# Attention scores from a rounded fp32 piece and its remainder, two heads in one stack

## The chip, the cores and the metric

One core of a Trainium2 chip runs the whole program. The metric is device time in microseconds of one execution; three runs of the kernel before gave 535.3, 537.18 and 537.81 us, median 537.18.

## The reference

Input x is (4, 512, 256) in fp32. Each group of four columns is rotated by two angles of its batch. The result goes through one transformer block with adaptive layer norm: a scale and a shift per batch come from a sine embedding of the timestep and a matrix. Then

```
q, k, v = x Wq + bq, x Wk + bk, x Wv + bv       # 16 heads of 16
scores  = q k^T / 4 + attention_bias            # bias (4, 16, 512, 512), 67 MB in all
scores  = -inf where src_mask                   # mask (4, 1, 512, 512)
x       = x + softmax(scores) v Wo + bo
out     = x + gelu2(ln(x) W1 + b1) W2 + b2      # 1024 wide, gelu2(x) = x sigmoid(1.702 x)
```

All in fp32. The scores are large enough that they need more than one bf16 piece of q and k.

## The kernel before, in words

The engines run their own instruction lists, written out by hand, and meet only in semaphores; every DMA is issued by SyncE in one order. There are three phases: a prologue (rotation, layer norm, q, k and v of batch 0), four attention batches, and the feed-forward of all batches.

**q and k as terms.** TensorE makes q and k transposed, 128 channels (8 heads of 16) by 128 tokens a tile, four tiles a batch. `qk_full` holds one tile of both. It is split in three bf16 pieces in `parts`: ScalarE casts (`cast_first`, L605), the remainder is formed (`first_rest`, L370, into `qk_rest`), cast again (`cast_second`, L611), and the rest of that is formed (`second_rest`, L380). The remainders run on VectorE in the prologue and on GpSimd in the loop, between its mask additions.

A product over 16 channels would use 16 of 128 rows of TensorE. So each channel gets six rows, one for each pair of pieces in TERMS (L50), and one product over 96 rows sums all six. The rows are laid out by way of DRAM. `store_parts` (L354) writes each piece to the places of `term_rows` where it occurs. A batch has two sets of stores (i = 0 and 1: the first and the second eight heads), of six transfers each: three pieces of q and three of k. `stack` (L339) loads one group of four heads, q and k in one transfer each, into 96 rows of `stack_q` and `stack_k`; each has two places for groups, so the load for group g waits until the products of group g - 2 are done.

**A batch.** It has 64 units; unit u is one of 8 blocks, one of four heads and 128 of the queries. `qk` (L821) makes scores of 128 by 512 in a PSUM bank; for one head of the four (ON_PE) a second product adds the mask. VectorE adds the bias from `ring` and takes the row extreme (L1145), ScalarE exponentiates (L632), TensorE transposes (L842), VectorE or ScalarE copies to `probs`, and a block's 32 products with V (L853) follow. The projections of the next batch are spread over the units of the present one; `first_turn` (L778), at unit 11, is the first, and it needs x of the next batch scaled and shifted (L499, L505) by GpSimd.

**The bias.** It comes in 16 loads a batch of two halves of 512 KB, four loads of room in `ring`; GpSimd adds the mask to three of four halves (L493). `load_bias` (L411) waits until the units that used the room are summed.

**SyncE's order.** In batch b (L441), among the bias loads c = 4 to 19: `stack` of groups 2 and 3 after c = 6 and 10; the first set of stores for the next batch after c = 15, `stack` of its group 0 after c = 17, the second set after c = 18, and `stack` of its group 1 last, followed by the bias load c = 4 of the next batch. `stack` of group 0 waits for the first set of stores to have landed, that of groups 1 to 3 for both. Before batch 0 SyncE also waits for both sets (L439).

GpSimd's order puts `scale_x` behind the masks of c = 3 and `shift_x` behind those of c = 4.

Of the kernel before, what the change touches and what calls it, by code (L numbers as in the profile page):

```python
# [19 lines left out]
P = 128  # L20
# [29 lines left out]
TERMS = [(0, 1), (0, 0), (0, 2), (1, 0), (1, 1), (2, 0)]  # L50
# [3 lines left out]
MOVES = 2  # L54
# [3 lines left out]
for side in range(2):  # L58
    for part in range(3):
        at = [i for i, term in enumerate(TERMS) if term[side] == part]  # L60
        step = at[1] - at[0] if len(at) > 1 else 1
        assert at == list(range(at[0], at[-1] + 1, step))
        STORES.append((side, part, at[0], at[-1], step))
# [19 lines left out]
CAST_AT, REST_AT, CAST2_AT, REST2_AT = 2, 4, 5, 8  # L83
# [21 lines left out]
def rotate_then_attend_then_feed_forward(nc, x, theta, phi, timestep, bias, mask, w_ada, b_ada, wq, bq, wk, bk,  # L105
                                         wv, bv, wo, bo, w1, b1, w2, b2, g2, beta2, const, out):
    with ExitStack() as ctx:
# [6 lines left out]

        term_rows = nc.dram_tensor("term_rows", (4, P, len(TERMS), S), BF16, kind="Internal").ap()

# [13 lines left out]
        qk_rest = sb("qk_rest", [P, 2, 4, P])  # L130
# [41 lines left out]
        parts = sb("parts", [P, 3, 4, S], BF16, stack=attention)  # L172
        mask_add = sb("mask_add", [P, TILES, S], BF16, stack=attention)
        scores = sb("scores", [P, NSC, S], stack=attention)
        stack_q = sb("stack_q", [ROWS, 2, 4, S], BF16, stack=attention)
        stack_k = sb("stack_k", [ROWS, 2, 4, S], BF16, stack=attention)
# [41 lines left out]
        ready = sem("ready")  # L218
        angle_step = sem("angle_step")
# [25 lines left out]
        cast2 = sem("cast2")  # L245
        rest2 = sem("rest2")
# [92 lines left out]
        def stack(eng, b, g, first=False):  # L339
# [6 lines left out]
            for dst, m in ((stack_q, g // 2), (stack_k, 2 + g // 2)):  # L346
                eng.dma_start(dst[:, g % 2, :, :], term_rows[m, r:r + 64].rearrange("(h d) s n -> (d s) h n", h=4))\
                    .then_inc(stacked[g % 2], 16)
# [5 lines left out]
        def store_parts(eng, b, i):  # L354


            if i == 0:

                eng.wait_ge(rest2, NT * (b + 1))
                eng.wait_ge(cast2, NT * (b + 1))  # L360
# [3 lines left out]
            for side, part, lo, hi, step in STORES:  # L364
# [3 lines left out]
                              parts[:, part, m:m + 1, :].broadcast_to([P, n, S])).then_inc(stored, 16)  # L368

        def first_rest(eng, s, t):  # L370

            eng.wait_ge(qk_out, 2 * s + 2)
            eng.wait_ge(cast1, s + 1)
            if not isinstance(s, int) or s > 1:
                eng.wait_ge(cast2, s - 1)
                eng.wait_ge(rest2, s - 1)
            eng.tensor_tensor(qk_rest[:, t % 2, :, :], qk_full[:, t % 2, :, :], parts[:, 0, :, P * t:P * t + P], ALU.subtract)\  # L377
                .then_inc(rest1, 1)

        def second_rest(eng, s, t):  # L380

            eng.wait_ge(rest1, s + 1)
            eng.wait_ge(cast2, s + 1)
            eng.tensor_tensor(parts[:, 2, :, P * t:P * t + P], qk_rest[:, t % 2, :, :], parts[:, 1, :, P * t:P * t + P],
                              ALU.subtract).then_inc(rest2, 1)
# [3 lines left out]
        def _(sp):  # L389
# [37 lines left out]
            store_parts(sp, 0, 0)  # L427
            stack(sp, 0, 0, first=True)
# [47 lines left out]
        def _(pool):  # L476
            pool.memset(eps[:, :], EPS).then_inc(ready, 1)

            pool.memset(V[:, :, :, :], 0.0).then_inc(ready, 1)
# [42 lines left out]
            def batch(b, last):  # L522
                for c in range(2, LOADS + 2):
# [15 lines left out]
                    for t, at in enumerate(K_AT):  # L539
                        if not last:  # L540
                            if c == (at + REST_AT) // 4:
                                first_rest(pool, (b + 1) * NT + t, t)
                            if c == (at + REST2_AT) // 4:
                                second_rest(pool, (b + 1) * NT + t, t)
# [26 lines left out]
        def _(act):  # L571
# [39 lines left out]
            def cast_second(s, t):  # L611
                act.wait_ge(rest1, s + 1)
                act.activation(parts[:, 1, :, P * t:P * t + P], qk_rest[:, t % 2, :, :], ACT.Copy).then_inc(cast2, 1)

            for t in range(2):
                copy_xT(t, t, bank_of[t])
            for t in range(NT):
# [3 lines left out]
                cast_second(t, t)  # L621
# [39 lines left out]
            def batch(b, first, last):  # L661
                for u in range(UNITS):
# [19 lines left out]
                    if not last:  # L682
                        for t, at in enumerate(K_AT):
# [3 lines left out]
                            if u == at + CAST2_AT:  # L687
                                cast_second(s, t)
# [56 lines left out]
        def _(pe):  # L745
# [75 lines left out]
            def qk(b, u):  # L821
# [5 lines left out]
                mm = pe.matmul(s_bank(b, u)[:, :], stack_q[:, g % 2, j, P * q:P * q + P], stack_k[:, g % 2, j, :],  # L827
# [156 lines left out]
        def _(dve):  # L984
# [131 lines left out]
            for t in range(NT):  # L1116
# [3 lines left out]
                second_rest(dve, t, t)  # L1120
# [213 lines left out]
```

## Time and profile before

| | us |
|---|---|
| median of three runs | 537.18 |
| profiled execution | 535.94 |
| its span, first to last instruction | 534.2 |
| TensorE busy (matmul) | 449.3 |
| VectorE busy | 351.3 |
| ScalarE busy | 354.4 |
| GpSimd busy | 285.2 |

The profiled execution's own time is a little longer than its span, since the span runs from the first to the last instruction. Busy times overlap: they say how much an engine had to do and not what set the end. Matmuls are pipelined, so TensorE's busy time holds the tails of its instructions. The DMA engines were busy for 60.2% of the span and moved 102.59 MB, 67 MB of it the bias. The mean granted TensorE clock was 0.949 of full speed.

### The profile page before, as it was taken

How to read it: one execution, taken by the hardware profiler on the slowest of the kernel's cores; microseconds unless marked ns; L12 is line 12 of the kernel's file. 1: busy time of each engine (PE TensorE's matmuls, PEld its weight loads, DVE VectorE, ACT ScalarE, POOL GpSimd, SP SyncE). 2: the span in 40 equal slices, each digit the busy share in tenths (PEclk: the TensorE clock that was granted, in tenths of full speed). 3: DMA queues.
4: the chain of work that ended last, by engine and by line, in shares of the span. 5: the costliest groups of instructions: out<-in, count | busy, mean ns of one | idle time of the engine just before them, and what ended most of it. 6: DMA issues, size and time to landing. Idle time of an engine off the chain costs nothing.

```text
span 534.2 us, 10327 instructions
## 1 busy us (share of the span) xinstructions
PE 449.3 (84%) x3504; PEld 339.2 (64%) x3504; DVE 351.3 (66%) x965; ACT 354.4 (66%) x605; POOL 285.2 (53%) x239
## 2 busy tenths in 40 slices
PE   0682539999897999998579999888999789999997
PEld 0460326776555687665458776666766569887987
DVE  2669936668676576887547678877889746354451
ACT  2265566679778567898746689887999655536170
POOL 1005565389998427998760799948874040011020
PEclk9797578999979899999979999999999899999999
DMA  5907964776998657699846769999793200001011
GB/s 179 344 6 205 334 247 127 248 216 202 341 320 279 184 163 215 205 334 334 302 108 198 216 195 292 342 313 301 218 345 128 80 0 2 14 26 39 0 41 39
DMA packets 71889, 102.59 MB, mean 192 GB/s; under 512 B 5152, under 2 KB 38432, under 8 KB 71840
## 3 DMA queue, kind: packets, MB, share of 16 engines
q1 hardware_dynamic: 71840, 101.97, 60.2%
q8 instruction: 27, 0.44, 0.3%
q14 instruction: 22, 0.18, 0.1%
HBM read 87.27 MB, written 14.68 MB: 191 GB/s over the span
## 4 chain that ended last, share of the span: by engine, by line
PE 53%; POOL 15%; DMA 10%; DVE 7%; ACT 6%; issue 5%; SPq 3%; DVEq 0%; ACTq 0%; POOLq 0%
PE bank_t L842 11%; POOL ring L493 10%; PE bank_c L853 8%; PE bank_s L827 6%; DMA ring<-in_fside_Bx16xSxS 5%; PE bank_t L946 5%; PE bank_c L962 4%; PE bank_m L962 4%; PE bank_m L768 3%; PE bank_m L775 2%; DMA term_rows<-parts 2%; ACT scores L632 2%; PE bank_s L832 2%; DMA stack_k<-term_rows 2%; SPq L367 2%
## 5 line engine op out<-in xcount | busy, mean ns | idle before, releaser
L1145 DVE CUSTOM_DVE_ANT_0 scores<-bank_s,ring 128x512 f32<-128x512 f32 x256 | 170.0, 685 | 71.0 <-PE bank_s L832 37.9
L632 ACT ACTIVATE scores<-scores,row_low 128x512 f32<-128x512 f32 x256 | 178.8, 720 | 56.1 <-DVE row_low L1145 54.3
L493 POOL TENSOR_TENSOR ring<-ring,mask_add 128x1024 f32<-128x1024 f32 x96 | 206.4, 2150 | 0.0
L842 PE MATMUL bank_t<-cst,scores 128*128 128x128 f32 x1024 | 156.6, 276 | 5.1 <-ACT scores L632 2.6
L842 PEld LDWEIGHTS bank_t<-cst,scores 128*128 128x128 f32 x1024 | 127.7, 143 | 40.8 <-issue 8.5
L827 PE MATMUL bank_s<-stack_k,stack_q 96*128 96x512 bf16 x256 | 100.0, 393 | 26.7 <-issue 16.2
L641 ACT ACTIVATE probs<-bank_t 128x512 f32<-128x512 f32 x160 | 93.7, 586 | 13.9 <-PE bank_t L842 13.9
L853 PE MATMUL bank_c<-probs,V 128*32 128x256 f32 x1024 | 67.5, 408 | 3.0 <-DVE ctx_tok L1170 3.0
L1155 DVE COPY probs<-bank_t 128x512 f32<-128x512 f32 x96 | 65.9, 686 | 1.6 <-PE bank_t L842 1.3
L827 PEld LDWEIGHTS bank_s<-stack_k,stack_q 96*128 96x128 bf16 x256 | 25.1, 98 | 49.4 <-DVE row_low L1145 26.1
L490 POOL TENSOR_TENSOR pool_spare<-eps 128x1 f32<-128x1 f32 x96 | 20.0, 209 | 66.6 <-ACT mask_add L588 33.7
L1260 DVE TENSOR_TENSOR gT_parts<-g_now,gT_parts 128x512 fp32r<-128x512 f32 x32 | 23.7, 770 | 43.5 <-ACT gT_parts L710 43.3
L853 PEld LDWEIGHTS bank_c<-probs,V 128*32 128x32 f32 x1024 | 31.9, 116 | 28.6 <-issue 13.6
L561 POOL TENSOR_TENSOR yb<-X,b_row 128x1024 f32<-128x1024 f32 x4 | 10.4, 2596 | 70.0 <-DVE o_sb L1254 70.0
L377 POOL TENSOR_TENSOR qk_rest<-qk_full,parts 128x512 f32<-128x512 f32 x12 | 14.0, 1166 | 56.1 <-issue 49.6
L719 ACT ACTIVATE g_now<-bank_t,b_col 128x512 f32<-128x512 f32 x24 | 16.5, 692 | 38.4 <-PE bank_t L946 38.4
L946 PE MATMUL bank_t<-hT_parts,w_parts 128*128 128x512 f32 x144 | 34.2, 391 | 0.0
L946 PEld LDWEIGHTS bank_t<-hT_parts,w_parts 128*128 128x128 f32 x144 | 26.8, 188 | 5.4
L768 PE MATMUL bank_m<-xT,w_qk 128*128 128x128 f32 x208 | 27.6, 276 | 0.0
L768 PEld LDWEIGHTS bank_m<-xT,w_qk 128*128 128x128 f32 x208 | 26.1, 192 | 0.9
L832 PE MATMUL bank_s<-mask_add,ident_half 128*128 128x512 bf16 x64 | 25.1, 393 | 0.0
L962 PE MATMUL bank_c<-w_parts,gT_parts 128*128 128x256 f32 x192 | 24.6, 286 | 0.0
(124 smaller groups left out, 523.1 us busy)
## 6 DMA issues: line engine op xcount, KB each, us to landing
ring<-in_fside_Bx16xSxS SPq DMA_DIRECT2D x128, 512.0 KB, 6.1
term_rows<-parts SPq DMA_DIRECT2D x16, 384.0 KB, 5.4
stack_q<-term_rows SPq DMA_DIRECT2D x16, 384.0 KB, 4.3
stack_k<-term_rows SPq DMA_DIRECT2D x16, 384.0 KB, 5.9
term_rows<-parts SPq DMA_DIRECT2D x16, 256.0 KB, 5.1
probs<-in_x SPq DMA_DIRECT2D x4, 512.0 KB, 9.4
term_rows<-parts SPq DMA_DIRECT2D x16, 128.0 KB, 5.4
w_raw<-in_L_cond_W SPq DMA_DIRECT2D x2, 1024.0 KB, 5.9
```

The costliest lines, as they stand in the source:

```text
L493: pool.tensor_tensor(src, src, mask_add[:, bass.ds(b * NT + q, 2), :], ALU.add).then_inc(masked, 1)
L632: act.activation(scores[:, u % NSC, :], scores[:, u % NSC, :], ACT.Exp, scale=-1.0, bias=row_low[:, u % NSC:u % NSC + 1]).then_inc(exped, 1)
L641: act.activation(probs_of(u), t_bank(b, u)[:, :].rearrange("p (k q) -> p k q", k=NT), ACT.Copy)\
L768: mm = pe.matmul(bank[:, at + P * m:at + P * m + P], w_qk[:, c, P * n:P * n + P], xT[:, t % 2, c, :], start=(c == 0), stop=(c == NC - 1))
L827: mm = pe.matmul(s_bank(b, u)[:, :], stack_q[:, g % 2, j, P * q:P * q + P], stack_k[:, g % 2, j, :], start=True, stop=(j != ON_PE))
L832: mm = pe.matmul(s_bank(b, u)[:, :], ident_half[:, :], mask, start=False, stop=True)
L842: mm = pe.transpose(t_bank(b, u)[:, P * k:P * k + P], scores[:, u % NSC, P * k:P * k + P], ident)
L853: mm = pe.matmul(bank_ctx[VW * j:VW * j + VW, :], V[:, k, 4 * (blk // 2) + j, :], probs[:, blk % 2, j, k, :], start=(k == 0), stop=(k == N ...
L946: mm = pe.matmul(ff_bank(f)[:, :], w1_parts[:, i, c, P * f:P * f + P], hT_parts[:, j, c, :], start=(c == 0 and n == 0), stop=(c == NC - 1 ...
L962: mm = pe.matmul(pair[t // 2][:, D * (t % 2):D * (t % 2) + D], gT_parts[:, j, f, P * t:P * t + P], w2_parts[:, i, f, :], start=(f == 0 and ...
L1145: dve.tensor_tensor_reduce(out=scores[:, u % NSC, :], in0=s_bank(b, u)[:, :], in1=ring[:, c % RING, u % 4 // 2, u % 2, :], scale=-1.0, sca ...
L1155: dve.tensor_copy(probs_of(u), t_bank(b, u)[:, :].rearrange("p (k q) -> p k q", k=NT)).then_inc(copied_dve, 1)
```

## The change

q and k are split in two pieces instead of three: `parts` holds a value rounded to the fp32r type that TensorE takes in one pass, and its remainder in the same type. Three terms are kept of the six (high by low, high by high, low by high), so a channel has 3 rows and a head 48. A stack of 128 rows holds two heads: one in rows 0 to 47, one in rows 64 to 111. `stack_k` holds two heads in each of its two columns of tiles, and each head of `stack_q` has zeros where the other head's rows lie, so that a product over all 128 rows sums one head's terms. GpSimd clears both stacks once at the start. The rows in DRAM are fp32: as many bytes, half as many rows, 2 KB each in place of 1 KB. `stack` loads a group in four transfers in place of two, and `store_parts` a set in four in place of six. `qk_rest`, the second cast and the second remainder are gone, with their semaphores.

```diff
-TERMS = [(0, 1), (0, 0), (0, 2), (1, 0), (1, 1), (2, 0)]
+TERMS = [(0, 1), (0, 0), (1, 0)]
 ROWS = len(TERMS) * DH
-MOVES = 2
+MOVES = 4
...
-    for part in range(3):
+    for part in range(2):
...
-CAST_AT, REST_AT, CAST2_AT, REST2_AT = 2, 4, 5, 8
+CAST_AT, REST_AT = 2, 4
...
-        term_rows = nc.dram_tensor("term_rows", (4, P, len(TERMS), S), BF16, kind="Internal").ap()
+        term_rows = nc.dram_tensor("term_rows", (4, P, len(TERMS), S), F32, kind="Internal").ap()
...
-        qk_rest = sb("qk_rest", [P, 2, 4, P])
...
-        parts = sb("parts", [P, 3, 4, S], BF16, stack=attention)
+        parts = sb("parts", [P, 2, 4, S], F32R, stack=attention)
...
-        stack_q = sb("stack_q", [ROWS, 2, 4, S], BF16, stack=attention)
-        stack_k = sb("stack_k", [ROWS, 2, 4, S], BF16, stack=attention)
+        stack_q = sb("stack_q", [P, 2, 4, S], F32R, stack=attention)
+        stack_k = sb("stack_k", [P, 2, 2, S], F32R, stack=attention)
...
# stack
-            for dst, m in ((stack_q, g // 2), (stack_k, 2 + g // 2)):
-                eng.dma_start(dst[:, g % 2, :, :], term_rows[m, r:r + 64].rearrange("(h d) s n -> (d s) h n", h=4))\
-                    .then_inc(stacked[g % 2], 16)
+            for a in range(2):
+                at = 64 * a
+                for dst, m in ((stack_q[at:at + ROWS, g % 2, a:4:2, :], g // 2), (stack_k[at:at + ROWS, g % 2, :, :], 2 + g // 2)):
+                    src = term_rows[m, r:r + 64].rearrange("(h a d) s n -> a (d s) h n", h=2, a=2)
+                    eng.dma_start(dst.bitcast(F32), src[a]).then_inc(stacked[g % 2], 16)
...
# store_parts
-                eng.wait_ge(rest2, NT * (b + 1))
-                eng.wait_ge(cast2, NT * (b + 1))
+                eng.wait_ge(rest1, NT * (b + 1))
+                eng.wait_ge(cast1, NT * (b + 1))
...
-                              parts[:, part, m:m + 1, :].broadcast_to([P, n, S])).then_inc(stored, 16)
+                              parts[:, part, m:m + 1, :].bitcast(F32).broadcast_to([P, n, S])).then_inc(stored, 16)
# first_rest
-            if not isinstance(s, int) or s > 1:
-                eng.wait_ge(cast2, s - 1)
-                eng.wait_ge(rest2, s - 1)
-            eng.tensor_tensor(qk_rest[:, t % 2, :, :], qk_full[:, t % 2, :, :], parts[:, 0, :, P * t:P * t + P], ALU.subtract)\
+            eng.tensor_tensor(parts[:, 1, :, P * t:P * t + P], qk_full[:, t % 2, :, :], parts[:, 0, :, P * t:P * t + P], ALU.subtract)\
                 .then_inc(rest1, 1)
...
# second_rest (L380) and cast_second (L611) go, with their calls on DVE, GpSimd and ScalarE
...
             store_parts(sp, 0, 0)
+            sp.wait_ge(cleared, 2)
             stack(sp, 0, 0, first=True)
...
             pool.memset(eps[:, :], EPS).then_inc(ready, 1)
+            pool.memset(stack_q[:, :, :, :].bitcast(F32), 0.0).then_inc(cleared, 1)
+            pool.memset(stack_k[:, :, :, :].bitcast(F32), 0.0).then_inc(cleared, 1)
             pool.memset(V[:, :, :, :], 0.0).then_inc(ready, 1)
...
-                mm = pe.matmul(s_bank(b, u)[:, :], stack_q[:, g % 2, j, P * q:P * q + P], stack_k[:, g % 2, j, :],
+                mm = pe.matmul(s_bank(b, u)[:, :], stack_q[:, g % 2, j, P * q:P * q + P], stack_k[:, g % 2, j // 2, :],
                                start=True, stop=(j != ON_PE))
```

## Rows read from the trace of the kernel before

**Rows 1.** The page, part 4: the chain that ended last, shares by engine.

```profile
PE 53%; POOL 15%; DMA 10%; DVE 7%; ACT 6%; issue 5%; SPq 3%; DVEq 0%; ACTq 0%; POOLq 0%
```

**Rows 2.** Chain of waits, 388 to 406 us: start us, us, what.

```profile
400.47 0.22 PE bank_s L827
400.69 0.44 PE bank_t L842 x4
```

**Rows 3.** Timeline of SyncE's queue (start us, us, what), 210 to 262 us.

```profile
227.54 5.05 SPq L367 DMA_DIRECT2D term_rows<-parts  x6
...
237.08 0.48 SPq L347 DMA_DIRECT2D stack_k<-term_rows  x1
...
253.80 0.33 SPq L347 DMA_DIRECT2D stack_q<-term_rows  x1
```

**Rows 4.** Chain of waits over the whole span: start us, us, what.

```profile
66.59 6.74 DMA ring<-in_fside_Bx16xSxS
...
255.76 6.43 DMA ring<-in_fside_Bx16xSxS
...
434.27 4.11 PE bank_t L946 x18
```

**Rows 5.** Busy us by engine, TensorE clock, DMA share, GB/s, 226 to 246 us.

```profile
226.00:246.00 20.00, 17.53 (x159) 11.78 (x157) 15.82 (x48) 17.87 (x33) 20.00 (x18) 1.00 1.00 303
```

**Rows 6.** Waits of SyncE's queue, whole span: us in total, times, longest us.

```profile
SPq L337 <- DMA term_rows<-parts: 11.6, 3, 4.5
```

**Rows 7.** TensorE's waits at L760 in batches 0, 1 and 2 (three stretches).

```profile
PE bank_m L760 <- POOL X L505: 8.0, 1, 8.0
...
PE bank_m L760 <- POOL X L505: 2.2, 1, 2.2
...
PE bank_m L760 <- POOL X L505: 7.3, 1, 7.3
```

**Rows 8.** Timeline of ScalarE, 36 to 48 us: idle time before in brackets.

```profile
36.88 0.63 ACT L613 ACTIVATE parts<-qk_rest 128x512 bf16<-128x512 f32 x1 [0.81 <-DVE qk_rest L377]
37.41 1.40 ACT L582 ACTIVATE X<-probs,sincos 128x512 f32<-128x512 f32 x2
38.72 0.61 ACT L609 ACTIVATE parts<-qk_full 128x512 bf16<-128x512 f32 x1
40.14 0.63 ACT L613 ACTIVATE parts<-qk_rest 128x512 bf16<-128x512 f32 x1 [0.81 <-DVE qk_rest L377]
```

**Rows 9.** Timeline of VectorE, 22 to 90 us.

```profile
40.87 0.69 DVE L384 TENSOR_TENSOR parts<-qk_rest,parts 128x512 bf16<-128x512 f32 x1 [0.77 <-ACT parts L613]
```

**Rows 10.** DMA packets at 21 (x), 44 (stores), 52 (stacks), 58 us (bias).

```profile
DMA packets 350, 0.35 MB, mean 346 GB/s; under 512 B 12, under 2 KB 350, under 8 KB 350
...
DMA packets 710, 0.68 MB, mean 342 GB/s; under 512 B 42, under 2 KB 710, under 8 KB 710
...
DMA packets 482, 0.48 MB, mean 238 GB/s; under 512 B 17, under 2 KB 482, under 8 KB 482
...
DMA packets 407, 0.78 MB, mean 388 GB/s; under 512 B 28, under 2 KB 28, under 8 KB 407
```

**Rows 11.** Groups of instructions by shape: busy us, mean ns, idle before.

```profile
L946 PEld LDWEIGHTS bank_t<-hT_parts,w_parts 128*128 128x128 f32 x144 | 26.8, 188 | 5.4
...
L827 PEld LDWEIGHTS bank_s<-stack_k,stack_q 96*128 96x128 bf16 x256 | 25.1, 98 | 49.4 <-DVE row_low L1145 26.1 <-issue 22.1
...
L479 POOL MEMSET V<- 128x2048 f32 x1 | 1.8, 1804 | 0.0
```

**Rows 12.** Timeline of TensorE, 215.9 to 217.3 us.

```profile
216.03 0.60 PE L842 MATMUL bank_t<-cst,scores 128*128 128x128 f32 x4
216.46 1.06 PE L768 MATMUL bank_m<-xT,w_qk 128*128 128x128 f32 x8
```

**Rows 13.** Timeline of ScalarE, 215 to 225 us.

```profile
216.85 0.62 ACT L613 ACTIVATE parts<-qk_rest 128x512 bf16<-128x512 f32 x1
```

**Rows 14.** Timeline of GpSimd, 0 to 75 us.

```profile
8.62 0.29 POOL L483 CAST ident_half<-cst 128x128 bf16<-128x128 f32 x1 [5.78 <-DMA angle<-in_condB_phi]
```

More of the change, by code:

```diff
@@ L218, in rotate_then_attend_then_feed_forward @@
         ready = sem("ready")
+        cleared = sem("cleared")
         angle_step = sem("angle_step")
@@ L244, in rotate_then_attend_then_feed_forward @@
         rest1 = sem("rest1")
-        cast2 = sem("cast2")
-        rest2 = sem("rest2")
         v_moved = sem("v_moved")
@@ L373, in first_rest @@
             eng.wait_ge(cast1, s + 1)
-            if not isinstance(s, int) or s > 1:
-                eng.wait_ge(cast2, s - 1)
-                eng.wait_ge(rest2, s - 1)
-            eng.tensor_tensor(qk_rest[:, t % 2, :, :], qk_full[:, t % 2, :, :], parts[:, 0, :, P * t:P * t + P], ALU.subtract)\
+            eng.tensor_tensor(parts[:, 1, :, P * t:P * t + P], qk_full[:, t % 2, :, :], parts[:, 0, :, P * t:P * t + P], ALU.subtract)\
                 .then_inc(rest1, 1)
[L380 to L385, printed above, removed]
         @block.sync
@@ L542, in batch @@
                                 first_rest(pool, (b + 1) * NT + t, t)
-                            if c == (at + REST2_AT) // 4:
-                                second_rest(pool, (b + 1) * NT + t, t)
             for b in range(B):
@@ L609, in cast_first @@
                 act.activation(parts[:, 0, :, P * t:P * t + P], qk_full[:, t % 2, :, :], ACT.Copy).then_inc(cast1, 1)
-            def cast_second(s, t):
-                act.wait_ge(rest1, s + 1)
-                act.activation(parts[:, 1, :, P * t:P * t + P], qk_rest[:, t % 2, :, :], ACT.Copy).then_inc(cast2, 1)
             for t in range(2):
@@ L620, in _ @@
                     copy_xT(t + 2, t + 2, bank_of[t + 2])
-                cast_second(t, t)
                 if t + 1 < B:
@@ L686, in batch @@
                                 cast_first(s, t, b + 1)
-                            if u == at + CAST2_AT:
-                                cast_second(s, t)
             for b in range(B):
@@ L1119, in _ @@
                     qk_bias(t + 1, t + 1, bank_of[t + 1])
-                second_rest(dve, t, t)
                 v_bias(t, t, 0, bank_of[t], 0)
```

## The prediction

> **What bounds the kernel now.** I read the chain of waits first, then what TensorE waited for by batch, then the stretches of time in which one engine or the queue is full, and last the single instructions that the change touches. The chain names TensorE for 53% of the span, GpSimd for 15% and the DMA for 10% [rows 1]: an average over stages with different limits, so the stages are taken apart.
>
> Feed-forward, from about 430 us on, is untouched. Each of the four attention batches has two kinds of stretch. In one TensorE runs nearly without a gap: a unit is a score product (0.22 us) and four transposes (0.44 us) following each other directly [rows 2]. The other begins when SyncE issues the first set of term stores for the next batch (227.54 us in batch 1) and ends when the first bias load of the next batch that stands behind the last stack load has landed (255.76 + 6.43 = 262.19 us) [rows 3, 4]. In it the DMA engines are full (share 1.00 from 226 to 246 us, [rows 5]). SyncE cannot issue the last stack load, and the bias load behind it in the same queue, before the second set of stores has landed; it waited for stores three times, 11.6 us in all [rows 6]. GpSimd masks that bias half, and only then scales x, so TensorE waits for L505: 8.0, 2.2 and 7.3 us in batches 0, 1 and 2 [rows 7]. The prologue has the same tail: the first such bias load is issued at 66.59 us, when the stores of L432 are through (L439), and lands 6.74 us later [rows 4].
>
> So there are four places where DMA time goes straight into the end, each with two stack loads on its path, and TensorE's own pace counts in between.
>
> **Part by part.**
>
> *Prologue chain.* ScalarE's second cast and VectorE's second subtraction go. ScalarE waited 0.81 us for each remainder and then cast it at a pitch of about 0.5 us: 36.88 to 37.41 us, before the rotation it owes batch 3 and the first cast of the last tile (38.72) [rows 8]. Without these that cast comes 1.3 us earlier, and some 0.4 us more from the same in the tile before; behind it the second cast (40.14) and the subtraction that ends the parts at 41.56 us [rows 8, 9] go as well, 1.45 us. Together 3.2 us earlier, so do the stores, and VectorE's three rotations behind them.
>
> *Stores.* Each set moves 1.57 MB as before, in 4 transfers for 6, in rows of 2 KB for 1 KB. 1 KB rows are stored at 342 GB/s (4.6 us); 2 KB rows of bias come in at 388 (4.05 us) [rows 10]. I take 0.5 us off each set: bounds nothing and 0.6.
>
> *Stack loads, the term that decides.* One stack is 0.786 MB as before. Two loads into 96 rows become four, two into rows 0 to 47 and then two into rows 64 to 111, with 2 KB packets for 1 KB. The old ones run at 238 GB/s, 3.3 us a stack. That is not the price of 1 KB packets: x, in 1 KB rows into 128 partitions, comes at 346 GB/s [rows 10]. What sets the stack apart is where it writes (96 rows) or how it reads. If 2 KB packets cure it, it runs as the bias does, 388 GB/s: 2.0 us, 1.3 saved. If the rows reached at one time set the rate, it falls with them, down to 119 GB/s when 48 are half as good as 96: 6.6 us, 3.3 lost. I stay nearer to the measured row than to that end, since the second half can start while the first drains: 4.5 us, 1.2 lost per stack. The stack lies in a full queue, so this goes to whatever comes next there.
>
> The Trainium skill, page "SBUF — State Buffer", section "Door 1: The DMA port swizzle", says that bandwidth goes by the SBUF ports that the partitions reach, and that rows within one half of 64 reach only 8 of 16. By its 27.2 GB/s a port, an estimate, the fullest ports of rows 0 to 47 take 64 KB, 2.4 us, and both halves 4.7 us, 1.4 lost instead of 1.2, and the sum below comes out 1.6 us longer. The trace agrees so far that 96 rows are slower than 128 (238 against 346 GB/s, rows 10).
>
> *SyncE.* A stack takes four issues for two, at 0.48 us each [rows 3]. Before the bias load that ends the stretch this is 1.0 us on the path in each of three batches. In the prologue it hides behind the stack data already queued, and without that cover would cost 1.9 us. Two issues fewer per store set gain nothing, because the queue is full then. Each added wait (SyncE on the clearing) is long fulfilled.
>
> *Score product on TensorE.* One rounded-fp32 product for one bf16 product, 512 columns each. Feed-forward runs that form: 18 in 4.11 us, 0.228 us each [rows 4], against 0.22. I take 0.01 us more per unit. The weight load grows (mean 98 to 188 ns [rows 11]) but should stay hidden behind the last transpose: products with fp32 weights follow four transposes after 0.43 us (216.03 to 216.46, [rows 12]), as score products do. Bounds: 0 and the whole 0.09 us. The Trainium skill, page "TensorE: Matmul & The Clock Gate", section "Weight-path perf modes — Fast Weight Load (FWL) and DoubleRow", says that loads of 128 weights are sped up unless they are fp32, which speaks against the change; by its rates (32 against 128 cycles at 1.2 GHz, an estimate) 0.08 us per product would be laid bare, which is rival 4. Rows 12 show no such step. The zero rows add no columns.
>
> In the stretches that TensorE sets, about 37 units a batch (from the turn at unit 11 to the load that needs unit 48) and the 64 of the last batch, this is 0.4 us three times and 0.6 once.
>
> *Casts and subtractions in the loop.* ScalarE loses four casts a batch, two of them in the run in which it has no gap (one at 216.85 us, its next 5.8 us later, pitch 0.5 [rows 13]): 1.0 us. GpSimd loses four subtractions; they mostly bring it nearer to its next bias load, and I take 0.2 us. Together 1.2 us in each of batches 0 to 2, bounds 0 and 2.4.
>
> *Clearing the stacks.* V's 2048 columns take 1.8 us [rows 11], so 6144 columns take 5.4 us, ahead of V's own. GpSimd then idled 5.78 us for the angles [rows 14]; hidden. Uncovered it would be 5.4 us once, but GpSimd's next work is tens of microseconds off.
>
> **Sum.** Prologue: -3.2 - 2 x 0.5 + 2 x 1.2 = -1.8. Full-queue stretch, three times: -2 x 0.5 + 1.0 + 2 x 1.2 = +2.4, so +7.2. TensorE's stretches: 3 x (0.4 - 1.2) = -2.4. Last batch +0.6. Total +3.6 us. The profiled execution took 535.94 us (span 534.2 and 1.7 around it), so 539.5; the median of the runs shown, 537.18, lies 1.2 above it: 541 us. With d the microseconds lost per stack, the time is 531.2 + 8 d. What is late next is again the bias load behind the last stack, and TensorE at L760.
>
> **Rivals.**
>
> 1. *Packet size sets the stack's rate.* Then d = -1.3 and 521 us. This rival and the next end on the faster side, from the point where a stack runs at over 212 GB/s (3.7 us, d under 0.4). For it: bias runs at 388 GB/s. Against it: 1 KB rows into 128 partitions run at 346 [rows 10].
> 2. *The stack runs as before.* d = 0, 531 us, faster by 1.1%: the shorter prologue and the lost casts are what is left.
> 3. *Half the rows, half the rate.* d = 3.3, 558 us. It takes over from the forecast where 48 rows at a time give under 146 GB/s (5.4 us, d over 2.1). Against it: the halves can overlap.
> 4. *The weight load is laid bare.* 0.09 us for 175 products in place of 0.01 on TensorE's stretches: 14 us more, 555 us. Against it: rows 12. That a rounded-fp32 product runs as more than one pass falls here too; rows 4 speak against it, one pass in 0.228 us.
>
> **How the numbers follow.** Forecast (d from 0.6 to 2.1; 536 to 548 us): 0.50. Rival 1: 0.18. Rival 2: 0.17. Rival 3: 0.08. Rival 4: 0.04. Others, such as a store that gains nothing and casts that gain more: 0.03. Slower means over 539.9 us and faster under 534.5 (0.5% of 537.18, about what can be told from no change). The forecast gives 0.36 slower and 0.14 same; rivals 3 and 4 and half of the rest slower; rival 1 faster; rival 2 0.13 faster and 0.04 same. So 0.32, 0.18 and 0.50. The range 520 to 553 us holds the forecast and rivals 1 and 2, and leaves out rivals 3 and 4 and the tails, under 0.2; the likeliest case alone is 536 to 548.
>
> **What would show it.** Throughput while only stack packets move: below 238 GB/s for the forecast, near 388 for rival 1, near 119 for rival 3. The first score product some 3 us earlier, whatever the DMA does. The last parts written near 38.3 us. The stretch from the first stores to the landed bias load, 34.7 us now in batch 1, near 37. Score product to transpose 0.23 us in the last batch, and transposes to score product still 0.44; 0.5 there means rival 4. TensorE's waits for L505 grow in batches 1 and 2. The forecast is wrong if the stack's rate rises, or if the wait for stores does not pass to TensorE.

## The result, and the profile after

The changed kernel takes 544.1 us (median of 4 runs, 543.7 to 545.7) where the kernel before takes 537.5 in the same comparison: 1.0123 times as long, 95% interval 1.0087 to 1.0159. (A ratio leaves disturbed runs out, here and below, and so can differ a little from that of the medians.) The forecast was 541 us. The profiled execution took 544.4 us, 8.4 more than that of before, and it is taken apart by the same marks as the prediction: the turn of the next batch's x (L744 now, L760 before) in batches 0, 1 and 2, and the first feed-forward products.

TensorE's timeline at the turn in the kernel before (start us, us, what; in brackets the wait before it):

```profile
80.24 0.69 PE L760 MATMUL bank_m<-cst,X 128*128 128x128 f32 x2 [7.95 <-POOL X L505]
...
172.60 0.44 PE L760 MATMUL bank_m<-cst,X 128*128 128x128 f32 x2 [2.20 <-POOL X L505]
...
269.11 0.69 PE L760 MATMUL bank_m<-cst,X 128*128 128x128 f32 x2 [7.27 <-POOL X L505]
```

The same of the changed kernel:

```profile
76.67 0.69 PE L744 MATMUL bank_m<-cst,X 128*128 128x128 f32 x2 [6.57 <-POOL X L498]
...
172.41 0.69 PE L744 MATMUL bank_m<-cst,X 128*128 128x128 f32 x2 [6.07 <-POOL X L498]
...
270.42 0.69 PE L744 MATMUL bank_m<-cst,X 128*128 128x128 f32 x2 [4.60 <-POOL X L498]
```

| stretch | forecast, us | measured, us |
|---|---|---|
| start to the turn in batch 0 | -1.8 | -3.6 |
| to the turn in batch 1 | +1.6 | +3.4 |
| to the turn in batch 2 | +1.6 | +1.5 |
| to the first feed-forward products (434.27 before [rows 4], 442.55 after) | +2.2 | +7.0 |
| sum | +3.6 | +8.3 |

The last stretch is the furthest off, by 4.8 us; the first came out 1.8 us better than forecast and the second 1.8 worse. What the changed kernel's page shows (part 4, the chain's shares; part 5, the score product and its weight load: busy us, mean ns, idle before):

```profile
PE 53%; DMA 13%; POOL 13%; DVE 7%; issue 5%; ACT 5%; SPq 3%; DVEq 0%; another core or an unknown queue 0%; ACTq 0%; POOLq 0%
...
L811 PE MATMUL bank_s<-stack_k,stack_q 128*128 128x512 f32 x256 | 128.3, 504 | 28.0 <-issue 13.5
...
L811 PEld LDWEIGHTS bank_s<-stack_k,stack_q 128*128 128x128 f32 x256 | 50.4, 198 | 49.5 <-issue 32.3
```

The DMA's share of the chain has grown from 10 to 13% [rows 1]. That alone says little about the stacks: by the pages' shares by line the stores went from 2 to 5% and the stack loads from 2 to 3%, and part of the stores' growth is in the prologue, where the chain now passes through the landing of a set (51.64 to 64.40 us) and before passed in part through SyncE's issues of it. The weight load takes 198 ns for 98 [rows 11]. TensorE's waits over the whole span (us in total, times, longest):

```profile
PE bank_m L744 <- POOL X L498: 17.2, 3, 6.6
...
PE bank_s L811 <- DMA stack_k<-term_rows: 7.5, 3, 3.4
```

The turns wait 17.2 us where they waited 17.5 [rows 7]: in total no more than before (in batch 1 it is 3.9 us more, in batches 0 and 2 less). The other line has grown: the first score product of a batch waits for its stack, 7.5 us in three places, where the kernel before waited 1.1 us in one. The prediction had put the loss at the turn. SyncE's queue waits for stores at this line more than twice as long as before [rows 6]; with the waits for stores that the view puts down to other lines it is 29.4 us for 16.7:

```profile
SPq L335 <- DMA term_rows<-parts: 24.8, 4, 7.6
```

**The rate of a stack.** What the DMA moved in 24 us of batch 2 (326 to 350 us), in 40 slices of 0.6 us, in the kernel before: the queue is full, at about 390 GB/s, with a dip (247 to 263) where stack packets are among the others.

```profile
GB/s 225 335 341 384 382 394 348 372 391 365 365 347 348 283 365 396 372 389 406 369 247 254 251 258 249 263 369 382 393 358 367 379 384 384 381 381 398 410 399 403
```

The changed kernel in the same 24 us:

```profile
GB/s 79 174 239 225 362 352 403 403 413 399 413 348 382 399 355 423 386 365 328 369 331 178 188 184 219 198 246 229 215 154 205 178 314 389 403 403 410 403 410 399
```

Before, six slices at 254 GB/s on average: against 390 this loses 3.6 x (1 - 254/390) = 1.3 us. After, eleven slices at 200: 6.6 x (1 - 200/390) = 3.2 us. So by this count a stack in the full queue costs 1.9 us more. A stack by itself, the third one of batch 0, in slices of 0.25 us from 86 us on, in the kernel before:

```profile
GB/s 0 0 0 0 29 156 115 172 287 307 365 279 254 217 160 188 254 197 225 246 242 217 221 393 369 393 418 352 352 377 385 385 385 385 393 385 402 369 393 385
```

And from 83 us on in the changed kernel:

```profile
GB/s 0 0 0 0 82 115 319 352 287 164 131 172 180 139 139 213 221 172 139 164 148 148 131 131 213 254 369 393 393 377 385 377 377 393 434 352 377 360 393 377
```

After three quick slices the rate settles: before at 225 GB/s (12 slices from 279 to 221), after at 168 (17 slices from 164 to 254). At those rates a stack of 0.786 MB takes 3.5 and 4.7 us, 1.2 more; these are estimates, since it is a choice which slices count, and the last of them hold bias packets too. The times from the first issue of a stack to its last landing agree roughly: for the third stack of batches 0 to 2 6.0, 6.1 and 5.4 us before and 6.6, 7.1 and 6.7 after, 1.0 more on average, and for the stack in the full queue 9.2, 9.2 and 8.6 before and 11.2, 10.4 and 11.1 after, 1.9 more. The forecast's d was 1.2, so it lies at the lower end of what was found, 1.0 to 1.9. The estimate that the prediction worked out from the Trainium skill's rate per port (page "SBUF — State Buffer", section "Door 1: The DMA port swizzle") was 4.7 us for a stack in the two halves; the rate of the slow slices, 168 GB/s, agrees.

**Where it goes.** The chain of waits of the changed kernel, batch 2 into batch 3:

```profile
336.10 9.71 DMA stack_k<-term_rows
...
345.94 0.77 PE bank_s L811
346.71 0.85 PE bank_t L826 x4
347.56 0.43 PE bank_s L811
347.99 0.85 PE bank_t L826 x4
...
351.83 0.28 PE bank_s L811
352.11 0.44 PE bank_t L826 x4
```

The last load of the stack goes at 336.10 into a full queue and lands 9.7 us later; TensorE waits 3.4 of them. Then it runs at half speed: a product 0.43 us, four transposes 0.85, until the transposes at 352.11 take 0.44 again. The windows of the two kernels say the same (busy us of PE, PEld, DVE, ACT, POOL; the granted clock is the third number from the end). Before:

```profile
340.00:346.00 6.00, 5.56 (x51) 4.06 (x44) 4.31 (x14) 5.51 (x11) 6.00 (x5) 1.00 1.07 345
346.00:352.00 6.00, 5.62 (x60) 3.72 (x59) 4.49 (x14) 4.03 (x8) 2.89 (x5) 1.00 0.95 339
```

After:

```profile
340.00:346.00 6.00, 2.65 (x35) 1.44 (x27) 1.53 (x5) 3.44 (x7) 4.39 (x4) 0.92 1.05 221
346.00:352.00 6.00, 6.00 (x24) 5.19 (x25) 4.00 (x12) 2.73 (x5) 4.52 (x4) 0.52 1.05 405
```

Granted clock 0.52, nearly all of it at the lower of the two levels (1.2 GHz), for some 6 us after the wait: 3 us lost, almost as much again as the wait itself. How long it lasts varies: after the wait of 2.7 us in batch 1 (to 248.50 us) the clock was at 0.57 for 249 to 252 us and at 0.86 for 252 to 255.

**The score product.** The chain in the last batch, where TensorE waits for no load, over one block of eight units:

```profile
394.60 0.49 PE bank_s L811
395.09 0.07 issue
395.16 0.60 PE bank_t L826 x4
395.76 1.86 PE bank_c L837 x32
397.62 0.43 PE bank_s L811
398.05 0.23 PE bank_s L816
398.29 0.44 PE bank_t L826 x4
398.72 0.23 PE bank_s L811
...
403.28 0.50 PE bank_s L811
...
404.45 1.86 PE bank_c L837 x32
```

Behind transposes a product is 0.23 us, 0.01 more than before [rows 2], as forecast. But two of the eight are not behind transposes: one follows the 32 products with V (0.43), one waits for its bank (0.49, 0.50). In the kernel before these two are 0.32 and 0.39:

```profile
395.92 0.39 PE bank_s L827
...
396.97 1.86 PE bank_c L853 x32
398.83 0.32 PE bank_s L827
...
405.40 1.86 PE bank_c L853 x32
```

Each is 0.11 longer, about what the weight load has grown by (0.10): nothing long stands in front of it there that could hide it. That it is the load, and not another trait of the fp32 form or its 128 rows, fits these rows; no run separates the two. Block to block, from one L837 to the next, it is 8.69 us (395.76 to 404.45) for 8.43 (396.97 to 405.40).

### The profile page after: what moved, and what is told of

It reads as the page before. It is cut to its first block, busy times and chain, and to the rows that moved or that the text cites. A ratio compares the mean times of both kernels' runs of the same rounds, so it can differ in the third digit from the quotient of the medians.

```text
span 542.5 us, 10252 instructions
## 1 busy us (share of the span) xinstructions
PE 457.2 (84%) x3472; PEld 357.2 (66%) x3504; DVE 349.5 (64%) x961; ACT 348.1 (64%) x589; POOL 278.9 (51%) x229
## 4 chain that ended last, share of the span: by engine, by line
PE 53%; DMA 13%; POOL 13%; DVE 7%; issue 5%; ACT 5%; SPq 3%; DVEq 0%; another core or an unknown queue 0%; ACTq 0%; POOLq 0%
PE bank_t L826 11%; POOL ring L486 8%; PE bank_c L837 8%; PE bank_s L811 7%; DMA term_rows<-parts 5%; PE bank_t L930 5%; PE bank_c L946 4%; PE bank_m L946 4%; DMA ring<-in_fside_Bx16xSxS 4%; DMA stack_k<-term_rows 3%; PE bank_m L752 2%; PE bank_m L866 2%; POOL parts L374 2%; PE bank_s L930 2%; PE bank_m L759 1%
## 5 line engine op out<-in xcount | busy, mean ns | idle before, releaser
L811 PE MATMUL bank_s<-stack_k,stack_q 128*128 128x512 f32 x256 | 128.3, 504 | 28.0 <-issue 13.5
L826 PEld LDWEIGHTS bank_t<-cst,scores 128*128 128x128 f32 x1024 | 129.8, 144 | 24.4 <-issue 7.4
L811 PEld LDWEIGHTS bank_s<-stack_k,stack_q 128*128 128x128 f32 x256 | 50.4, 198 | 49.5 <-issue 32.3
L837 PE MATMUL bank_c<-probs,V 128*32 128x256 f32 x1024 | 66.7, 404 | 3.0 <-DVE ctx_tok L1153 3.0
L374 POOL TENSOR_TENSOR parts<-qk_full,parts 128x512 fp32r<-128x512 f32 x12 | 15.4, 1282 | 70.8 <-ACT parts L600 70.8
L837 PEld LDWEIGHTS bank_c<-probs,V 128*32 128x32 f32 x1024 | 31.8, 115 | 27.7 <-issue 12.0
L552 POOL TENSOR_TENSOR yb<-X,b_row 128x1024 f32<-128x1024 f32 x4 | 10.4, 2599 | 70.0 <-DVE o_sb L1237 70.0
L930 PE MATMUL bank_t<-hT_parts,w_parts 128*128 128x512 f32 x144 | 34.2, 391 | 0.0
L946 PEld LDWEIGHTS bank_c<-w_parts,gT_parts 128*128 128x128 f32 x192 | 23.5, 191 | 0.6 <-DVE gT_parts L1243 0.6
```

Of the source, the lines that this page charges most:

```text
L374: eng.tensor_tensor(parts[:, 1, :, P * t:P * t + P], qk_full[:, t % 2, :, :], parts[:, 0, :, P * t:P * t + P], ALU.subtract)\
L826: mm = pe.transpose(t_bank(b, u)[:, P * k:P * k + P], scores[:, u % NSC, P * k:P * k + P], ident)
L837: mm = pe.matmul(bank_ctx[VW * j:VW * j + VW, :], V[:, k, 4 * (blk // 2) + j, :], probs[:, blk % 2, j, k, :], start=(k == 0), stop=(k == N ...
L930: mm = pe.matmul(ff_bank(f)[:, :], w1_parts[:, i, c, P * f:P * f + P], hT_parts[:, j, c, :], start=(c == 0 and n == 0), stop=(c == NC - 1 ...
L946: mm = pe.matmul(pair[t // 2][:, D * (t % 2):D * (t % 2) + D], gT_parts[:, j, f, P * t:P * t + P], w2_parts[:, i, f, :], start=(f == 0 and ...
```

## The experiments

Theory S: the loss is the stacks' loads into 48 neighbouring rows, through the wait for the stack and the clock behind it. Theory W: it is the weight load of the product. The forecast's gain, the dropped casts, had to be priced as well. All ratios below are to the kernel before, run on the same chip; 0.1% is 0.54 us.

**Rows at every second partition (S against the number and size of the transfers).**

```diff
-    at = 64 * a
-    dst: stack_q[at:at + ROWS, ...], stack_k[at:at + ROWS, ...]
+    rows = slice(33 * a, 33 * a + 2 * ROWS - 1, 2)
+    dst: stack_q[rows, ...], stack_k[rows, ...]
```

> The changed kernel with one thing different: the 48 rows of a head go to every second partition, 0 to 94 for the first head of a pair and 33 to 127 for the second, instead of 0 to 47 and 64 to 111. The same four transfers, bytes, 2 KB packets and zeros. Theory S (what costs is that a load writes into 48 neighbouring rows of one half at a time; the full-queue stretch of batch 2 lost 3.5 us per stack for 1.3 before): the stretches of about 200 GB/s shorten to at most the 3.5 us that they lasted before, at 240 GB/s or more, the score products no longer wait for stack_k (7.5 us now), TensorE's clock does not fall after 345 us, and the time is 526 to 535 us. Rival T (it is the number of transfers, their size of 192 KB, or how the rows are read): the rate stays near 165 GB/s for a stack alone and the time within 2 us of 544.

Measured: 534.7 us, ratio 0.999 (0.995 to 1.003). The same bytes in as many transfers, and the slowdown is gone. The stack by itself (0.25 us slices from 80 us on):

```profile
GB/s 0 0 0 0 0 0 49 123 246 377 246 369 262 238 303 230 303 361 254 303 303 303 328 254 279 246 254 311 270 270 254 238 287 197 229 279 319 377 401 344
```

24 us of batch 2 (0.6 us slices from 318 us on):

```profile
GB/s 109 266 222 362 393 399 403 413 406 413 362 369 365 348 403 403 406 399 416 331 218 219 222 246 277 259 287 294 321 389 386 389 393 410 403 410 403 406 413 406
```

And TensorE's waits, the line of the stack:

```profile
PE bank_s L811 <- DMA stack_k<-term_rows: 3.4, 2, 1.7
```

Alone, the stack's bytes pass at 293 GB/s (ten slices, 246 to 361), more than before the change, and about as fast as SyncE issues them (a load of 0.197 MB every 0.63 us is 310 GB/s, an estimate); in the full queue the dip is eight slices (218 to 294), 1.7 us lost for 3.2. Those are 4.8 us, not the 3.5 expected. The wait for the stack is 3.4 us in place of 7.5, and the granted clock stays at 1.00 from 326 to 413 us. So it is where the rows lie that makes the load slow, not the size or number of transfers (what it is about the place no run here separates), and it is worth 1.3 to 1.5% (the changed kernel's 1.0123, and 1.0141 in a second comparison, against 0.999): 7 to 8 us. (The profiled execution took 530.4 us, the fastest of the ten, so its waits are a guide only.) The stack in the full queue landed 8.0, 9.4 and 9.3 us after its first issue in this run, for 11.2, 10.4 and 11.1; in the later runs with spread rows it was 8.9 to 11.1, so this gain varies. The spread rows have a price: such a load takes SyncE 0.57 to 0.60 us to issue, for 0.33 to 0.43.

**The two halves in turn.**

```diff
-    for a in range(2):
-        for dst, m in ((stack_q of a), (stack_k of a)):
+    for side in range(2):
+        for a in range(2):
```

> The changed kernel with the four loads of a stack in another order: query rows of the first head, query rows of the second, then the same for the keys, so that neighbouring loads go to rows 0 to 47 and 64 to 111 in turn. Rows, bytes and issues of 0.33 to 0.47 us stay. If a stack is slow because two loads in a row fill the same half (4.7 us for one alone, 165 GB/s), the halves now overlap: above 220 GB/s alone, and 0.990 to 1.003 of the kernel before, where the changed kernel has 1.014. If each load is slow by itself, because 48 neighbouring rows take only so much while SyncE's issues hold the next one back, nothing changes: 1.009 to 1.016.

Measured: 541.4 us, ratio 1.011 (1.0055 to 1.0165). The time lies in the range of the second expectation, the rate between the two. The stack by itself (0.25 us slices from 83 us on):

```profile
GB/s 0 0 0 0 82 131 270 377 279 205 205 230 131 164 213 172 148 213 246 221 197 205 270 279 385 352 385 393 385 393 393 418 369 434 352 352 352 377 385 385
```

The slow slices (205 to 205, thirteen of them) average 196 GB/s, better than 168, worse than 225, so neighbouring loads into different halves overlap in part at most. The four runs go from 537.9 to 544.5 us and the profiled one is the fastest, so whether the time moved is not settled.

**Half of each stack.**

```diff
-MOVES = 4
+MOVES = 2
-    for a in range(2):
+    for a in range(1):
```

> The changed kernel with only the first two of the four loads of each stack; the second head of each pair keeps zero rows, so its scores are left out. Theory S: each stack loses half of its 4.7 us and the fullest stretch half of its 3.5, and two issues of 0.43 go as well, so 2.3 to 3.2 us on each place where a stack is on the path, and the wait for stack_k and the lower clock in batch 3 go: 522 to 532 us. Rival (the stacks lie beside other work and the casts, products and stores make the time): 541 us or more.

Measured: 531.6 us, ratio 0.990 (0.986 to 0.993), 2.2 to 2.4% under the changed kernel, some 12 us. Half the bytes of eight stacks, 3.1 MB, would be 8 us at 390 GB/s; the rest goes to the slowness of the rows and to the two issues saved, which this run does not tell apart. This is what theory S expected; on its own it would not separate bytes from rows.

**The product alone: taken from the changed kernel, and put into the kernel before.** Both kernels leave out the scores of q and k (the product runs over small tiles of zeros); the transfers stay. The first edit:

```diff
-mm = pe.matmul(s_bank(b, u)[:, :], stack_q[...], stack_k[...],
+mm = pe.matmul(s_bank(b, u)[:, :], dummy_q[...], dummy_k[...],
```

> The changed kernel with its transfers and waits as they are, but the score product takes two small bf16 tiles of zeros (96 rows), so the scores are the mask and the bias alone: the weights load in 98 ns again. Theory W (the fp32 weight load is laid bare where the product waited for its bank and behind the attention-times-V products, two of eight units, 0.11 us each, and each other unit costs 0.01 to 0.02): the period of eight units in the last batch goes from 8.69 back to 8.43 us, 1.9 us in the last batch and about 1 in each other, 538 to 541 us. If the stacks' transfers alone decide: 543 us or more. If the score product's own form is the whole loss: 533 us or less.

> The kernel before, with its score product taken from two small fp32r tiles of zeros (128 rows) and all else as it was, so the scores are the mask and the bias alone. It adds the new product without the new transfers. Theory W: the period of eight units goes from 8.43 to 8.69 us; 256 units make 8 us at most, but the stretches that wait for a transfer take up about a third, so 540 to 543 us. If a product costs 0.01 us more, as the forecast had it: 537.5 to 539 us.

Measured: without it 540.5 us, 1.0076 (1.0038 to 1.0113); with it in the kernel before 540.7 us, 1.011 (1.004 to 1.018). The chain's products with V in the last batch, of the changed kernel with bf16 products (three blocks from the one to the other):

```profile
386.88 1.86 PE bank_c L842 x32
...
412.17 1.86 PE bank_c L842 x32
```

And of the kernel before with the fp32 form (one block):

```profile
392.45 1.86 PE bank_c L859 x32
401.14 1.86 PE bank_c L859 x32
```

(412.17 - 386.88) / 3 = 8.43 us and 8.69 us: the period goes with the form of the product, whatever the transfers are. In time it is 0.5 to 0.65%, 2.5 to 3.5 us, taken from the changed kernel (about as large as the intervals of the ratios) and 5.9 us (2.3 to 9.5) put into the one before; the forecast had 1.8. Theory W is right that the new product costs more where no transpose is in front of it, and too small for the whole: 540.5 us is still slower than before.

**Both away, the casts alone, and the changed kernel again.** The second kernel below has both edits, spread rows and small bf16 product; the third is the kernel before without its second cast and second subtraction, which stores the remainder in the third piece's place too (its core):

```diff
-    eng.tensor_tensor(qk_rest[:, t % 2, :, :], qk_full[...], parts[:, 0, ...], ALU.subtract)
+    eng.tensor_tensor(parts[:, 1, :, P * t:P * t + P], qk_full[...], parts[:, 0, ...], ALU.subtract)
-    cast_second(s, t)
-    second_rest(...)
```

> The changed kernel once more, unaltered, beside the next three, as their anchor. It was 1.2% slower than the kernel before; every theory expects that again, 1.009 to 1.016 times it.

> The changed kernel with both suspected costs taken away: rows at every second partition and a bf16 score product on two small tiles of zeros (the scores are left out). If the stacks and the product make the loss and touch different stretches, their gains add: 8.5 us by the rows and 2.7 by the product, 11 us under the changed kernel, 0.98 of the kernel before. If they share a wait (a faster TensorE only waits longer for the same loads), it is no better than the rows alone, 0.995. Below 0.97 would mean that the rest of the change gains more than the shorter prologue and the casts were thought to, 6.8 us less the waits that they run into.

> The kernel before without its second cast and its second subtraction; the remainder is written once, in bf16, and stored in place of the third piece too, so the third piece is left out. It prices the gain of the change alone. The forecast gave 3.2 us in the prologue and 1.2 in each of three batches: 6.8 us, 0.987 of the kernel before. If the casts lie beside the full DMA queue in the loop, only the prologue is gained: 0.994. If the stretch behind the last stack takes all of it: 1.000.

Measured: again 545.4 us, 1.0141 (1.008 to 1.020); both 534.4 us, 0.9945 (0.991 to 0.998); casts alone 532.8 us, 0.9943 (0.991 to 0.998). 545.4 - 534.4 is the 11 us expected. (The 0.98 written beside the 11 us was a slip: 2% under 1.014 is 0.994.) So corrected, that expectation and the other, 0.995, cannot be told apart by the ratio. That the gains add is likely, as 0.9945 lies under the 0.999 of the rows alone, but the intervals overlap and it is not shown. Two things follow. The changed kernel without its two costs is as fast as the kernel before without its casts: stores in 2 KB rows, SyncE's issues and the spread rows' own rate together come to nothing that can be told (0.4%). And the casts are worth 0.57%, 3.1 us (1.1 to 5.0), where the forecast had 6.8. TensorE's turns in that kernel:

```profile
76.30 0.69 PE L738 MATMUL bank_m<-cst,X 128*128 128x128 f32 x2 [7.65 <-POOL X L492]
...
169.09 0.69 PE L738 MATMUL bank_m<-cst,X 128*128 128x128 f32 x2 [6.73 <-POOL X L492]
...
264.55 0.52 PE L738 MATMUL bank_m<-cst,X 128*128 128x128 f32 x2 [3.44 <-POOL X L492]
```

The prologue is 3.9 us shorter (76.30 for 80.24). From the turn in batch 0 to that in batch 2 it is 188.25 us for 188.87: 0.6 us in two batches where 2.4 were forecast. The three waits add up to 17.8 us, for 17.5 before. Where the rest of the gain went shows in another line of TensorE's waits in that kernel:

```profile
PE bank_s L805 <- DMA stack_k<-term_rows: 6.3, 3, 3.9
```

It is 1.1 us in the kernel before. TensorE's way from a turn to the next batch's first score product, without the wait, is 1.3 to 4.1 us shorter than in the kernel before, and it waits there for a stack that still lies in 96 neighbouring rows. So the 7.5 us of this wait in the changed kernel are not the work of the 48 rows alone: without the casts TensorE is ahead of SyncE's list, whatever the rows.

**The kernel before with spread rows.**

```diff
-    eng.dma_start(dst[:, g % 2, :, :], term_rows[m, r:r + 64]...)
+    for y in range(2):
+        rows = slice(33 * y, 33 * y + ROWS - 1, 2)
+        eng.dma_start(dst[rows, g % 2, :, :], src[y])
```

> The kernel before with its six bf16 products, but each stack tensor's 96 rows in two loads at every second partition (0 to 94 and 33 to 127) and 128 rows in the product, the unused ones cleared. Theory S: what limits a stack is where it writes, not the 1 KB rows, so its rate goes from about 240 to 290 GB/s or more, where four issues of 0.6 us set it; 0.5 to 0.9 us per stack, 8 of them partly on the path: 0.985 to 0.995 of the kernel before. If the 1 KB rows or the reads set the old rate: the rate stays near 240 and two issues more are lost each time, 1.000 to 1.010.

Measured: 537.5 us, ratio 0.9995 (0.995 to 1.004), between the two expectations, and so was the rate: in slices of 0.25 us, the third stack of batch 0,

```profile
GB/s 0 0 0 0 0 0 0 0 20 29 262 385 287 340 303 176 283 225 295 336 184 242 246 360 360 377 385 336 295 270 287 295 303 328 344 336 336 336 369 320
```

265 GB/s over eleven slices (287 to 246), for 225. The 96 neighbouring rows had less to gain than the 48, and two dearer issues are added; that these cancel the gain is likely, but was not separated.

**One bias load earlier, with spread rows; the same in the kernel before; and with the loads in turn.**

```diff
-STORE_AT, STACK_AT = [15, 18], 17
+STORE_AT, STACK_AT = [14, 17], 16
```

> Rows at every second partition, and the stores of the next batch's terms and its first stack one bias load (two transfers) earlier in SyncE's list: positions 14 and 17 for 15 and 18, and 16 for 17. The parts of batch 3 are finished at 319.6 us and SyncE reaches their stores at 326.1 (in the changed kernel), so the place in the list is what holds them, which is why the loop's dropped casts gave nothing. If so the last stack and the bias load behind it come up to 4 us earlier per batch and TensorE's waits for the shift of x (14.5 us with the spread rows) fall: 0.975 to 0.990 of the kernel before. If the full DMA queue sets the stretch whatever the order, the bias loads that are now behind make TensorE wait instead: 0.993 to 1.003.

> The kernel before with the same three positions one earlier and nothing else. Its parts of batch 3 are finished at 321.7 us and SyncE reaches their stores at 324.4, so there is less than one bias load of 3.9 to 4.5 us to gain. If the place in the list decides, 0.990 to 1.000 of the kernel before; if the full queue decides, 0.997 to 1.005; a wait of SyncE for the parts that holds up a bias load would make it 1.005 or more.

> Rows at every second partition, the earlier positions in SyncE's list, and the loads in the order of the query rows of both heads, then the keys of both: the three edits that each helped or did no harm by themselves. If turning between the two sets of rows helps once the issues run ahead (the loads with spread rows still move at only 205 to 295 GB/s in the full queue), the slow stretch near 331 us shortens by 1 us or so, and the time is 0.980 to 0.990 of the kernel before. If the rows alone set the rate now, 0.990 to 0.997, as with the two edits (0.993).

Measured: 534.3 us, 0.9932 (0.990 to 0.9965); the kernel before 532.8 us, 0.9905 (0.986 to 0.995); all three edits 532.2 us, 0.9946 (0.991 to 0.998). With spread rows the stores are issued earlier, as asked: 52.4 us behind the turn of batch 2 (265.95 us), where the spread rows alone had 56.6 (SyncE's timeline):

```profile
318.35 3.34 SPq L367 DMA_DIRECT2D term_rows<-parts  x4
```

TensorE no longer waits for a stack in any batch. But the turns wait longer, 21.6 us (the line below, of TensorE's waits) where the spread rows alone had 14.5, so most of it is given back:

```profile
PE bank_m L744 <- POOL X L498: 21.6, 3, 9.0
```

That is the second expectation, the full queue sets the stretch. In the kernel before the same edit came out at the better end of the first expectation, with a new wait of SyncE for the parts:

```profile
SPq L367 <- POOL parts L384: 4.7, 3, 1.7
```

So there the parts are late once the list is not. Whether the old rows gained more from it (0.95%) than the spread ones (0.999 to 0.9932) the intervals leave open. Loads in turn added nothing to spread rows (the second expectation). The spread rows with the earlier list beat both kernels of this case, the one before by 0.35 to 1.0% and the changed one by about 2% (0.9932 against 1.0123 and 1.0141); the kernel before with the earlier list alone is as fast.

## Why the forecast held, and where its steps did not

The time lies inside the likeliest case's own range (536 to 548 us) and 3 us above its value. Not all of its terms hold:

- *Stacks, d = 1.2.* The mechanism is the one named, the rows that a load reaches; 1.0 to 1.2 alone and 1.9 in the full queue. With the added issues and the stores (9.6 + 3.0 - 4.0) the forecast had 8.6 us for this part; the placing of the rows alone measured 7 to 8, and stores and issues, together with what the spread rows gain over the old ones, nothing. Rivals 1 and 2 fall with the rate of 168 GB/s. Rival 3's price was not reached, though in the full queue d came near its point.
- *Where the loss goes.* Wrong. It was to come out at the turn, behind the bias load. The turns wait as long as before, in total, and the first score product of the batch waits for the stack instead, 7.5 us for 1.1; the casts alone bring this wait to 6.3. The stretch from the first stores to the landed bias load in batch 1 did not grow to 37 us: 229.28 to 256.40 + 7.07 is 34.2, for 34.7. In batch 0 it grew by 2.3 us, as forecast (33.0 to 35.3), in batch 2 by 0.4 (34.5 to 34.9). With TensorE held inside the stretch, its end is not the only place where time is lost. Why it grew in batch 0 and not in the others was not tried.
- *Casts in the loop, 1.2 us three times.* Wrong, and with the product the step that moved the sum most: 0.6 us in two batches. ScalarE has no gap there, but ScalarE did not set the end: the wait for the stack took back what TensorE gained. In the changed kernel GpSimd has written the last parts of batch 3 at 318.30 + 1.28 = 319.6 us, and SyncE comes to their stores at 326.1; the timelines of the two:

```profile
318.30 1.28 POOL L374 TENSOR_TENSOR parts<-qk_full,parts 128x512 fp32r<-128x512 f32 x1 [1.72 <-ACT parts L600]
...
326.07 3.28 SPq L367 DMA_DIRECT2D term_rows<-parts  x4
```

  The place in SyncE's list decides, not the parts (in the kernel before there are 2.7 us between the two, 321.7 and 324.4).
- *Prologue.* The 3.2 us were 3.6 without the casts alone (first stores at 37.97 us, 41.59 before) and 2.7 and 3.2 in the two profiled executions of the changed kernel (38.89 and 38.35). The bias load behind the stores is issued at 64.42 us for 66.59 [rows 4], 2.2 earlier, close to the 1.8; it then lands in 5.3 us for 6.7, which was not foreseen.
- *Product, 0.01.* The mechanism of rival 4, in its small form: 0.01 in six units of eight, 0.11 in two. It was read off a place where a product follows transposes [rows 12], and that holds there. The term is 0.26 a block, 2.1 us in the last batch for 0.6 and 2.5 to 5.9 in all for 1.8. The Trainium skill, page "TensorE: Matmul & The Clock Gate", section "Weight-path perf modes — Fast Weight Load (FWL) and DoubleRow", has fp32 weights load slower; the trace agrees (198 for 98 ns), and about this difference shows in two units of eight. (The 32 cycles that the prediction takes from the page stand there for fp8 weights; the rows make the difference 0.10 us, for the 0.08 of that estimate.)
- *The clock.* Left out. One wait of 3.4 us cost 3 us more through 6 us mostly at the lower level.

Casts (3.1 for 6.8) and product (2.5 to 5.9 for 1.8) both missed to the same side, by 4.4 to 7.8 us together, and the stacks' part came out 0.6 to 1.6 lower; that leaves 2.8 to 7.2 us above the forecast, and 3 were measured. Stores and issues, forecast at -4.0 and +3.0, came to nothing: that two terms without effect nearly cancelled in the sum is luck, and helped the total. With the measured parts (rows 7 to 8, product 2.5 to 5.9, casts -3.1) the sum is +6 to +11 us; measured were +6.6 and, in the second comparison, +7.6 (1.23 and 1.41% of 537).

## What to carry to other kernels

In this kernel a load's rate went by the rows that it reached (48 neighbouring ones 168 GB/s, 48 at every second partition 293): when a tile is split for another engine's sake, keep each load's rows spread over the partitions, and price the dearer issue. A weight load that is hidden behind one instruction can be bare behind a shorter one and behind a wait (here 0.01 us in six units of eight and 0.11 in two), so count the places, not the mean. Before a gain on a busy engine is put into a sum, look at what its consumer waits for: here it was a fixed place in a queue's list, and moving that place by one was worth 0.95% to the old kernel (0.5 to 1.4%).

## What the runs showed of the chip that was not expected

- 48 rows at every second partition take 293 GB/s where 48 neighbouring rows take 168, and 96 neighbouring rows 225; the issue takes 0.57 to 0.60 us where it took 0.33 to 0.43.
- A slow load in a full queue goes with slower traffic beside it: the stack that takes about 4.7 us by itself, an estimate, goes with 200 GB/s for all traffic over 6.6 us, where the queue otherwise moves 390.
- After a wait of 3.4 us in which TensorE was idle, its clock was mostly at the lower level for about 6 us, and score products and transposes took twice their time; after a wait of 2.7 us it was there for about 3 us, and after waits of 1.6 and 1.7 us, with the spread rows, it stayed at 1.00.
